# Reordering the attention loop of a fused attention and mixture-of-experts kernel, with the expert weights split inside it and the tiles' experts found by GpSimd

## The chip, the cores and the metric

The kernel runs on one core of a Trainium2 chip. The core has TensorE (matrix products into PSUM), VectorE, ScalarE and GpSimd (elementwise work), SyncE (issues DMAs), an on-chip memory called SBUF with 128 partitions, and PSUM, where TensorE writes.
## The reference

The input x is 32 sequences of 256 tokens with 128 features, all in float32. Layer 1 is attention with 16 heads of 8 features, causal, with projections and biases, added to x and normalised over the features. Layer 2 is a mixture of 8 experts, of which each token takes the best two:

```python
x = layernorm(x + attention(x, qkv_w, qkv_b, out_w, out_b))      # 32 x 256 x 128
xt = x.reshape(-1, 128)                                          # 8192 tokens
scores = softmax(xt @ Wg.T)                                      # 8 experts
w, idx = top_k(scores, 2);  w = w / (w.sum(-1, keepdims=True) + 1e-20)
h = silu(xt @ W1[e].T) * (xt @ W3[e].T)                          # 352 hidden, per expert e
y = sum over the two chosen e of  w_e * (h_e @ W2[e].T)
out = layernorm(x + y)
```

## The kernel before

The program has three blocks one after the other; between blocks all engines wait for one another.

**Attention.** A loop over sequences (b, 32 of them), written out in full and software-pipelined: in visit b the engines work on several sequences at once. A visit has four groups, g = 0 to 3, of four heads each. Every engine has its own copy of this loop in its own written-out order, and this order is what the change edits. In a group, TensorE does:

- `scores(sb, h)`: the products of queries and keys for four heads of a later sequence, six groups ahead, written to `ps_s`, closed by the causal mask (a bf16 product of an identity with a mask of -1e30, L536). They serve only to find the row maxima. They wait until the previous group's maxima are taken (`max_done`), since there is one `ps_s`.
- `products(b, g, half)`: the transposed scores of this sequence, two heads per half, into `ps_st` (L549). Each half waits for the exponentials of the half before it. The first of a visit also waits for the shift rows to land.
- in between, one other piece of work: group 0 the output projection of b-2 (`project`, L512) and the query and key products of b+3 (`split_products`, L480); groups 1 and 3 the weighted sums of the values (`weighted`, L566); group 2 the transposes of the shift (`turn_shift`, L519) and heads (`turn_heads`, L497) and the values of b+1 (`values`, L487); group 3 ends with the transpose of the divided heads (`turn_mixed`, L505).

Project, split, heads, values and mixed share one PSUM bank, `ps_m`; each waits until the one before it has been copied out.

VectorE takes row maxima from `ps_s` (`row_max`, two instructions of two heads each, L369), joins them in group 1 into the shift (`make_parts`), makes the low part of the split queries and keys (`take_low`, L360), adds the projection to the residual and the logits (`take_project`: L390, L392, then statistics), takes the reciprocal of the row sums (`take_sums`, L406) and does nine small steps of expert choice (`choose`, L422 to L433). ScalarE does the exponentials (L306) and the copies out of PSUM (`take_...`). GpSimd zeroes the masked part of the exponentials (L235), multiplies heads by reciprocals (L227) and adds residuals. SyncE in each visit waits for `take_low`, writes the split queries and keys to DRAM (L179), loads zeros, x, four shift rows (L193), then the split back in another layout (L200, L204), and at the end of the visit the transposed input of the visit four ahead (`load_xt`, L163), in a ring of four.

**Routing.** From the chosen experts of all 64 tiles of 128 tokens it counts the tokens per expert, gives each (token, choice) a place in 136 tiles sorted by expert, and lists for each place its token (`pairs`) and for each tile its expert (`expert_of`). VectorE does this as one chain (`chain` waits for each result). Meanwhile SyncE loads the expert weights W1, W3 (1,408 KB each) and W2; ScalarE copies W1 and W3 to a rounded high part (`w_high`), and VectorE subtracts for the low part (`w_low`); ScalarE scales the normalised rows, and SyncE stores them in eight transfers (L712) once the routing weights are in them (`weights_ready`).

**Experts and combine.** For each of the 136 tiles: GpSimd gathers its rows, TensorE multiplies them by that expert's weights, GpSimd scatters the result. Then the two results of each token are added and normalised.

The printed functions have the line numbers of the profile.

## Time and profile before

| | us |
|---|---|
| time, median of 3 runs | 1101.94 (1090.05 to 1118.15) |
| profiled execution, its own time | 1109.36 |
| its span, first to last instruction | 1107.6 |
| attention, from the start to about | 573 |
| routing, to about | 617 |
| experts, to about | 1070 |
| combine, to the end | 1107.6 |

| engine | busy us | share of the span |
|---|---|---|
| TensorE | 872.3 | 79% |
| VectorE | 631.4 | 57% |
| GpSimd | 553.8 | 50% |
| ScalarE | 488.4 | 44% |

The table of shares is a mean over stages that have different limits, so it doesn't say what a change in one stage is worth. For that, the stage's own stretch is read, then the timeline of one visit: what each engine does, how long it was idle before (in brackets, with what ended the idle time), and which of the waits comes last. Names in the rows: PE is TensorE, DVE VectorE, ACT ScalarE, POOL GpSimd, SPq the DMA issues of SyncE; `out<-in` are the program's names of what is written and read. A merged row has a count (x4) and its duration is that of the whole run.

### The profile page before, as it was taken

To read this page: it belongs to the slowest core of one execution; us is meant where nothing else is said; L and a number is where in the kernel's file an instruction comes from. 1 tells how busy PE (TensorE), PEld (TensorE's weight loads), DVE (VectorE), ACT (ScalarE), POOL (GpSimd) and SP (SyncE) were. 2 spreads that over 40 slices of the span, in tenths; PEclk is the share of its full clock that TensorE was granted. 3 is DMA by queue.
4 is the path that set the end of the run, shared out by engine and by line. 5 is a ranking of instruction groups with operands and counts; after the bars stand their busy time and mean duration, and the time that the engine had idled before them with its cause. 6 is when DMAs were issued, how large, how long until landed. Compare 5 with 4: busy or idle time off the path is not lost. (4 is left out here: it accounts for less than half of the span.)

```text
span 1107.6 us, 22568 instructions
## 1 busy us (share of the span) xinstructions
PE 872.3 (79%) x7657; PEld 651.9 (59%) x7658; DVE 631.4 (57%) x1758; ACT 488.4 (44%) x1150; POOL 553.8 (50%) x719
## 2 busy tenths in 40 slices
PE   4789888888889888888845387887787868777866
PEld 3455555555556555555522277777677767776832
DVE  4547777776766776777559444444443434343435
ACT  1345656665555665655648132322222222222337
POOL 5134544454444454445540456666565656665553
PEclk9578999998988999999956699889888879898889
DMA  4222333233323233323028211111111111111258
GB/s 150 94 77 89 106 107 120 96 107 99 103 94 101 89 103 111 116 84 102 13 106 185 53 34 45 41 44 41 39 44 42 44 36 45 41 41 39 39 192 281
DMA packets 71597, 93.98 MB, mean 85 GB/s; under 512 B 10336, under 2 KB 50016, under 8 KB 71232
## 3 DMA queue, kind: packets, MB, share of 16 engines
q1 hardware_dynamic: 62640, 74.21, 21.2%
q0 software_dynamic: 8704, 17.98, 5.9%
q8 instruction: 66, 1.08, 0.4%
q14 instruction: 43, 0.35, 0.1%
q10 hardware_dynamic: 144, 0.35, 0.1%
HBM read 56.26 MB, written 34.14 MB: 82 GB/s over the span
## 5 line engine op out<-in xcount | busy, mean ns | idle before, releaser
L369 DVE TENSOR_REDUCE neg_max<-ps_s 128x6 f32<-128x768 f32 x256 | 233.3, 953 | 144.3 <-PE ps_s L536 144.2
L235 POOL TENSOR_SCALAR_AFFINE_SELECT probs<-probs 128x512 f32<-128x512 f32 x256 | 162.1, 638 | 221.8 <-ACT probs L306 221.8
L306 ACT ACTIVATE probs<-ps_st 128x768 f32<-128x768 f32 x256 | 207.8, 812 | 145.2 <-PE ps_st L549 144.9
L1062 POOL DMA_INDIRECT picked_rows<-rows_out,pairs x136 | 134.4, 988 | 135.6 <-ACT rows_out L1085 110.1
L1081 ACT ACTIVATE act_a<-ps_a 128x352 f32<-128x352 f32 x136 | 63.7, 468 | 312.9 <-remote 140.6
L1055 POOL DMA_INDIRECT xg<-x_rows,pairs x136 | 132.1, 971 | 79.8 <-issue 41.1
L1119 DVE TENSOR_TENSOR x_low<-ps_xy,x_high 128x128 fp32r<-128x128 f32 x136 | 39.3, 289 | 207.7 <-ACT x_high L1089 142.1
L549 PE MATMUL ps_st<-dense 32*128 32x256 f32 (+1 forms) x1024 | 119.3, 312 | 28.8 <-ACT probs L306 22.0
L549 PEld LDWEIGHTS ps_st<-dense 32*128 32x128 f32 x1024 | 80.6, 194 | 90.5 <-ACT probs L306 60.1
L1190 PE MATMUL ps_xy<-w_sb,h_t 128*128 (+1 forms) x816 | 127.4, 297 | 1.0 <-ACT rows_out L1085 1.0
L1190 PEld LDWEIGHTS ps_xy<-w_sb,h_t 128*128 128x128 f32 (+1 forms) x816 | 119.4, 210 | 5.9 <-issue 5.9
L566 PE MATMUL ps_o<-probs,v_ext 128*32 128x256 f32 (+1 forms) x2048 | 117.9, 352 | 0.0
L1172 PE MATMUL ps_a<-w_high,x_high 128*128 x136 | 61.6, 453 | 65.0 <-issue 31.0
L1127 DVE TENSOR_TENSOR h<-act_a,ps_b 128x352 f32<-128x352 f32 x136 | 70.5, 519 | 51.0 <-remote 33.5
L536 PE MATMUL ps_s<-mask_bf,ident_bf 128*128 128x256 bf16 x512 | 86.2, 296 | 0.0
L1172 PE MATMUL ps_b<-w_high,x_high 128*128 x136 | 61.7, 454 | 28.3 <-DVE h L1127 24.0
L566 PEld LDWEIGHTS ps_o<-probs,v_ext 128*32 128x32 f32 x2048 | 56.0, 114 | 36.0 <-issue 6.0
L1133 DVE COPY h_t<-ps_h 128x384 f32<-128x384 f32 x136 | 75.1, 552 | 0.4 <-PE ps_h L1204 0.4
L1204 PE MATMUL ps_h<-cst,h 128*128 128x128 f32 x408 | 72.9, 291 | 0.0
L1172 PEld LDWEIGHTS ps_a<-w_high,x_high 128*128 128x128 f32 x136 | 28.9, 212 | 74.1 <-issue 74.1
L533 PE MATMUL ps_s<-dense 32*128 32x256 f32 (+1 forms) x1024 | 62.4, 321 | 11.4 <-DVE neg_max L369 8.8
L533 PEld LDWEIGHTS ps_s<-dense 32*128 32x128 f32 x1024 | 42.8, 202 | 42.5 <-issue 26.0
(181 smaller groups left out, 1477.4 us busy)
## 6 DMA issues: line engine op xcount, KB each, us to landing
dense_rows<-split SPq DMA_DIRECT2D x32, 512.0 KB, 2.7
dense<-dense_rows SPq DMA_DIRECT2D x64, 256.0 KB
dense<-dense_rows SPq DMA_DIRECT2D x64, 128.0 KB
pick<-picked_rows SPq DMA_DIRECT2D x16, 512.0 KB, 6.4
x_rows<-y_all SPq DMA_DIRECT2D x8, 520.0 KB, 7.4
xt_sb<-xt SPq DMA_DIRECT2D x32, 128.0 KB, 3.0
x_sb<-x SPq DMA_DIRECT2D x32, 128.0 KB, 2.4
out<-normal SPq DMA_DIRECT2D x16, 256.0 KB
```

Of the source, the lines that this page charges most:

```text
L235: last = pool.affine_select(out=part, in_=part, compare_op=ALU.is_ge, fill=0.0, base=0, pattern=[[0, 2 * BLOCKS], [1, P]], channel_multipl ...
L306: act.activation(probs[:, g, 2 * half:2 * half + 2, 0:L + P], ps_st[:, :, 0:L + P], ACT.Exp, scale=float(HEAD_DIM) ** -0.5).then_inc(exp_d ...
L369: last = v.tensor_reduce(out=neg_max[:, h * GROUP + j:h * GROUP + j + 2, :], in_=ps_s[:, j:j + 2, 0:L + P].rearrange("p b (c t) -> p b c t ...
L533: mm(out, dense[rows, p, h, 0, k * P:(k + 1) * P], dense[rows, p, h, 1, 0:(k + 1) * P], start=k == 1, stop=False)
L536: last = mm(ps_s[:, j, P:L + P], ident_bf[:], mask_bf[:], start=False, stop=True)
L549: last = mm(out, dense[rows, p, g, 1, k * P:(k + 1) * P], dense[rows, p, g, 0, k * P:L], start=True, stop=True)
L566: last = mm(ps_o[QUAD * j:QUAD * (j + 1), k * P:L], v_ext[:, b % 2, k, g * GROUP + j, at:at + QUAD], probs[:, g, j, 0:L] if k == 0 else pr ...
L1055: pool.indirect_dma_start(out=xg[:, s % ROWS_IN, :], out_offset=None, in_=x1_rows, in_offset=bass.IndirectOffsetOnAxis(ap=pairs[:, s, 0:1] ...
L1062: pool.indirect_dma_start(out=out_rows, out_offset=bass.IndirectOffsetOnAxis(ap=pairs[:, i, 1:2], axis=0), in_=rows_out[:, i % ROWS_OUT, : ...
L1133: v.tensor_copy(h_t[:, turn % TURNED_RING, :], ps_h[:, turn % 2, 0:len(CHUNKS) * P]).then_inc(h_taken, 1)
L1172: last = mm(out, x_part[:, i % X_RING, :], w_part[:, cols], start=j == 0, stop=j == PARTS - 1)
L1190: last = mm(y_rows_at(i), h_t[0:rows, old % TURNED_RING, c:c + P], w2[0:rows, bass.ds(expert[old] * D + j * EXPERTS * D, D)], start=(j == ...
```

## The change

Attention, order within a visit:

- TensorE: in each group, scores first, then the first half of the products, and only then the causal mask that closes the scores (now `causal`) and, in group 2, the transposes of the shift.
- VectorE: `row_max` is cut in two halves. In group 0 the additions of the projection stand between them, and its statistics (now `statistics`) behind the second. `take_sums` goes from group 3, behind the row maximum, to the end of group 2.
- ScalarE: in group 2 the first exponential goes ahead of the copy of the shift.
- SyncE: `load_xt(b + 4)` goes from the end of a visit to its beginning.

Attention, added: in visits 0 to 15 SyncE loads one piece of W1 or W3 (one expert, 128 x 352); one visit later ScalarE copies it to `w_high` in group 1 and VectorE subtracts for `w_low` in group 3. In visits 16 to 18 SyncE loads W2. The buffers of the weights are now allocated for the whole program.

Routing: the loads, copies and subtractions of the weights go. The tiles' experts (how many of the eight ends a place has passed) are found by GpSimd, in eight comparisons and three additions, beside VectorE's chain; VectorE only takes the minimum with 7.

```diff
@@ SyncE, attention
             for b in range(FIRST, LAST):
+                if has(b + 4) and b >= 0:
+                    load_xt(b + 4)
...
                     sp.dma_start(x_sb[:, b % 2, :, :], x_v[b]).then_inc(x_landed[b % 2], 16)
+                if 0 <= b < pieces:
+                    if b >= 2:
+                        sp.wait_ge(piece_low, b - 1)
+                    sp.dma_start(piece[:, b % 2, :], (w1, w3)[b // E][:, piece_at(b % E)]).then_inc(
+                        piece_landed[b % 2], 16)
+                if pieces <= b < pieces + len(w2_parts):
...
-                if has(b + 4) and b >= 0:
-                    load_xt(b + 4)
@@ ScalarE, attention
+                    if has(b):
+                        exponentials(b, g, 0)
                     if g == 2 and has(b + 1):
                         take_shift(b + 1)
-                    if has(b):
-                        exponentials(b, g, 0)
...
+                    if g == 1 and 0 <= b - 1 < pieces:
+                        wait_landed(act, piece_landed, b - 1)
+                        act.activation(kept["w_high"][:, piece_at(b - 1)], piece[:, (b - 1) % 2, :], ACT.Copy).then_inc(
+                            piece_high, 1)
@@ VectorE, attention
                     if has(sb_):
-                        row_max(sb_, h)
+                        row_max(sb_, h, 0)
                     if g == 0 and has(b - 2):
                         take_project(b - 2)
+                    if has(sb_):
+                        row_max(sb_, h, 1)
+                    if g == 0 and has(b - 2):
+                        statistics(b - 2)
...
-                    if g == 3 and has(b - 1):
-                        take_sums(b - 1)
                     for step in CHOICES[g]:
                         if has(b - 2):
                             choose(b - 2, step)
+                    if g == 2 and has(b - 1):
+                        take_sums(b - 1)
+                    if g == 3 and 0 <= b - 1 < pieces:
+                        dve.wait_ge(piece_high, b)
+                        at = piece_at(b - 1)
+                        v.tensor_tensor(kept["w_low"][:, at], piece[:, (b - 1) % 2, :],
+                                        kept["w_high"][:, at].bitcast(F32), ALU.subtract).then_inc(piece_low, 1)
@@ TensorE, attention
                     if has(sb_):
                         scores(sb_, h)
+                    if has(b):
+                        products(b, g, 0)
+                    if has(sb_):
+                        causal(sb_, h)
                     if g == 2 and has(b + 1):
                         turn_shift(b + 1)
-                    if has(b):
-                        products(b, g, 0)
@@ GpSimd, routing
+            pool.wait_ge(ends_ready, 1)
+            places_at = consts_at("iota")[:, 0:places]
+            for e in range(E):
+                last = pool.tensor_scalar(passed[:, e, :], places_at, ends[:, e:e + 1], None, ALU.is_ge)
+            last.then_inc(end_passed, 1)
...
+            pool.tensor_tensor(passed[:, 0:4, :], passed[:, 0:4, :], passed[:, 4:8, :], ALU.add).then_inc(end_passed, 1)
...
+            pool.tensor_tensor(passed[:, 0, :], passed[:, 0, :], passed[:, 1, :], ALU.add).then_inc(end_passed, 1)
@@ ScalarE, routing
-            for i, landed in enumerate(raw_landed):
-                act.wait_ge(landed, 16)
-                part = slice(i * WIDE, (i + 1) * WIDE)
-                act.activation(w_high[:, part], w_raw[:, part], ACT.Copy).then_inc(high_done, 1)
@@ VectorE, routing
-            for i in range(2):
-                dve.wait_ge(high_done, i + 1)
-                part = slice(i * WIDE, (i + 1) * WIDE)
-                v.tensor_tensor(w_low[:, part], w_raw[:, part], w_high[:, part].bitcast(F32), ALU.subtract)
-                take(turns - 2 + i)
...
-            chain(v.tensor_tensor(
...
-            chain(v.tensor_reduce(out=expert_f[:], in_=ge_end[:], axis=AX.X, op=ALU.add))
-            v.tensor_scalar(expert_of[:], expert_f[:], E - 1.0, None, ALU.min)
+            take(turns - 2)
+            take(turns - 1)
+            dve.wait_ge(end_passed, 4)
+            v.tensor_scalar(expert_of[:], passed[:, 0, :], E - 1.0, None, ALU.min)
```

## Rows read from the trace of the kernel before

**Rows 1.** Busy time of each engine by stretch, granted clock, DMA share, GB/s.

```profile
90.00:250.00 160.00, 140.20 (x1664) 92.09 (x1664) 120.63 (x308) 98.13 (x186) 78.40 (x132) 1.00 0.32 104
...
573.00:617.00 44.00, 14.90 (x161) 8.58 (x162) 42.66 (x79) 30.96 (x81) 6.07 (x4) 0.58 0.80 196
```

**Rows 2.** Timeline of VectorE, one reciprocal per visit: start us, duration us.

```profile
94.67 0.34 DVE L406 RECIPROCAL rsum<-raw 128x32 f32<-128x32 f32 x1
110.34 0.34 DVE L406 RECIPROCAL rsum<-raw 128x32 f32<-128x32 f32 x1
...
517.24 0.34 DVE L406 RECIPROCAL rsum<-raw 128x32 f32<-128x32 f32 x1
```

**Rows 3.** Stretches again: the longest interval between two of these marks.

```profile
318.47:339.81 21.34, 19.21 (x160) 11.95 (x157) 12.28 (x32) 9.79 (x18) 7.78 (x13) 0.66 0.33 108
```

**Rows 4.** Timeline of TensorE in an undisturbed visit; brackets: idle before, and releaser.

```profile
174.41 0.41 PE L505 MATMUL ps_m<-cst,heads 128*128 128x128 f32 x2 [0.49 <-POOL heads L227]
...
174.75 0.45 PE L533 MATMUL ps_s<-dense 32*128 32x256 f32 x8
...
175.13 0.61 PE L536 MATMUL ps_s<-mask_bf,ident_bf 128*128 128x256 bf16 x4
...
175.67 0.45 PE L549 MATMUL ps_st<-dense 32*128 32x256 f32 x4
...
176.05 0.73 PE L512 MATMUL ps_m<-wo_sb,heads_t 128*128 128x136 f32 x4
...
177.02 0.44 PE L549 MATMUL ps_st<-dense 32*128 32x256 f32 x4 [0.24 <-ACT probs L306]
...
178.07 1.13 PE L480 MATMUL ps_m<-xt_sb,wqkv_sb 128*128 128x256 f32 x4 [0.61 <-DVE choice L392]
```

**Rows 5.** Timeline of the other engines around the same visit.

```profile
173.61 0.65 POOL L227 TENSOR_TENSOR heads<-raw,rsum 128x256 f32<-128x256 f32 x1 [2.02 <-DVE rsum L406]
...
173.80 0.49 DVE L426 TENSOR_TENSOR hit_b<-hit_b,cst 128x16 f32<-128x16 f32 x1
...
175.78 1.82 DVE L369 TENSOR_REDUCE neg_max<-ps_s 128x6 f32<-128x768 f32 x2 [1.28 <-PE ps_s L536]
...
176.16 0.81 ACT L306 ACTIVATE probs<-ps_st 128x768 f32<-128x768 f32 x1 [0.92 <-PE ps_st L549]
...
177.85 0.17 DVE L392 TENSOR_TENSOR choice<-ps_m,choice 128x16 f32<-128x16 f32 x1
...
182.56 0.87 DVE L360 SCALAR_TENSOR_TENSOR split<-ps_m,bqk_sb,split 128x256 fp32r<-128x256 f32 x2
```

**Rows 6.** Timeline of SyncE's DMA issues ahead of the same visit.

```profile
167.79 0.33 SPq L179 DMA_DIRECT2D dense_rows<-split  x1
...
169.38 2.46 SPq L193 DMA_DIRECT2D dense<-shift_t  x4
...
174.98 0.59 SPq L163 DMA_DIRECT2D xt_sb<-xt  x1
```

**Rows 7.** DMA issues by tensor: KB each, median us to landing.

```profile
bv_columns_sb<-bv_columns SPq DMA_DIRECT2D x1, 64.0 KB, 2.1
...
bqk_sb<-bqk SPq DMA_DIRECT2D x1, 1.0 KB, 3.4
```

**Rows 8.** VectorE in routing: one group by line, then the timeline of its end.

```profile
L872 DVE TENSOR_TENSOR w_low<-w_raw,w_high 128x2816 fp32r<-128x2816 f32 x2 | 6.2, 3094 | 0.0
...
611.14 1.30 DVE L875 TENSOR_TENSOR ge_end<-cst,ends 128x1088 f32<-128x1088 f32 x1
...
613.79 0.23 DVE L879 TENSOR_SCALAR expert_of<-expert_f 128x136 int32<-128x136 f32 x1
...
616.36 0.30 DVE L894 SCALAR_TENSOR_TENSOR pairs<-row,empty 128x136 int32<-128x136 f32 x1
```

**Rows 9.** SyncE in routing: its issues, then its waits (total, times, longest).

```profile
590.96 17.13 SPq L712 DMA_DIRECT2D x_rows<-y_all  x8
...
SPq L638 <- DMA x_rows<-y_all: 5.6, 1, 5.6
```

More of the change, by code:

```diff
@@ L46, in attention @@
     FIRST, LAST = -3, n + 2
+    pieces = 2 * E
+    w2_parts = range(0, HIDDEN, P)
     spent = kept["spent"]
@@ L362, in take_low, with row_max @@
                 last.then_inc(split_taken, 1)
[L364 to L372 removed]
+            def row_max(b, h, half):
+                if half == 0:
+                    wait(dve, s_done, b, GROUPS, h)
+                    if h == 0:
+                        wait(dve, parts_ready, b - 1)
+                j = 2 * half
+                last = v.tensor_reduce(out=neg_max[:, h * GROUP + j:h * GROUP + j + 2, :],
+                                       in_=ps_s[:, j:j + 2, 0:L + P].rearrange("p b (c t) -> p b c t", t=P),
+                                       axis=AX.X, op=ALU.max, negate=True)
+                if half:
+                    last.then_inc(max_done, 1)
             def make_parts(b):
@@ L796, in _ @@
             chain(v.tensor_copy(needed[:], needed_i[:]))
-            chain(v.tensor_tensor_scan(ends[:], ones[:, 0:E], needed[:], 0.0, ALU.mult, ALU.add))
+            v.tensor_tensor_scan(ends[:], ones[:, 0:E], needed[:], 0.0, ALU.mult, ALU.add).then_inc(ends_ready, 1)
+            dve.wait_ge(ends_ready, 1)
             chain(v.tensor_tensor(starts[:], ends[:], needed[:], ALU.subtract))
```

60 lines of the change are left out of this document (27 added, 33 removed).

## The prediction

> **What bounds the kernel now.** I read the view by stretches first. Attention fills the first 573 us; in its undisturbed part TensorE is busy 140.20 of 160.00 us at full clock and every other engine is at 120.63 or less, so TensorE with its waits sets the pace there. In routing VectorE is busy 42.66 of 44.00 us, so there VectorE does [rows 1]. The expert and combine stages are not edited. Next I took one instruction that occurs once per visit of the attention loop as a clock hand: the reciprocal of the row sums. From 94.67 to 517.24 us lie 26 intervals, 422.57 us together, 16.25 on average, while an undisturbed one takes 110.34 - 94.67 = 15.67 [rows 2]. The 422.57 - 26 x 15.67 = 15.2 us above that are intervals in which the granted clock fell from 2.4 to 1.2 GHz for a time; the longest takes 21.34 us at a mean of 0.66 [rows 3]. Of an undisturbed interval TensorE is idle (160 - 140.20) / 160 x 15.67 = 1.94 us [rows 1]. The reader should see where: 0.49 before the turn of the heads (released by GpSimd), 0.24 before the second half of the transposed scores (by ScalarE), 0.61 before the split products (by VectorE) [rows 4]; the rest, some 0.6, is of the same kind as the second in the other groups.
>
> **TensorE's order, on one visit.** Time zero is the scores at 174.75. Before: scores 0, causal 0.38, first half of the transposed scores ("products") 0.92, project 1.30, second half 2.27, split 3.32 [rows 4]. So scores cost 0.38 of issue, causal 0.54, a half 0.38, project about 0.66 of its 0.73. After: scores 0, first half 0.38, causal 0.75, project 1.29, free at 1.95. The exponential starts 0.49 after its half (176.16 against 175.67) and takes 0.81 [rows 4, 5], so with 0.05 for the release the second half could go at 0.38 + 0.49 + 0.81 + 0.05 = 1.73: it goes at 1.95 without a wait, and 0.24 is gone. The same holds in the groups with weighted sums (0.86 long).
>
> **The split products.** The row maximum begins 0.11 after causal ends (175.78 against 175.67) and both halves take 1.82 [rows 4, 5]. Before, the projection is taken after both: the choice addition ends at 177.85 + 0.17 = 178.02 and the split goes 0.05 later. After, only one half lies ahead: 1.29 + 0.11 + 0.91 = 2.31, plus about 0.5 for the two additions, split at 2.86. That is 0.46 earlier, but TensorE is free at 2.32, so 0.54 of waiting remain: causal's own shift by 0.38 eats much of what halving gives. The other partner in this wait, the load of the transposed input, was issued at 174.98 [rows 6]; at 2.1 us to landing for 64 KB [rows 7] and more for its 128 KB it lands near the same 178. Issued a whole visit earlier, it is out of the way. Without that move the 0.46 could not be had.
>
> **The heads' turn.** The reciprocal stands behind a row maximum of 1.82; GpSimd's multiplication (0.65) waits for it, TensorE for that [rows 4, 5]. Moved ahead of this row maximum, it comes about 1.8 us earlier than needed to cover a wait of 0.49: gone. Its 0.34 goes into one of VectorE's gaps (1.28 idle before the row maximum at 175.78 [rows 5]). Late next is the shared bank: with exponentials ahead of the shift copy on ScalarE, the copy of the turned heads ends after TensorE's second half, and the values wait; I estimate 0.2.
>
> So 0.54 + 0.2 = 0.74 of 1.94 remain, and an interval takes 15.67 - 1.20 = 14.47. Adding issue pitches instead gives 14.1, the lower end.
>
> **What the weight pieces add in 16 visits.** ScalarE: one copy of 352 columns, under the 0.81 of an exponential with 768 [rows 5], after its last copy in group 1. VectorE: 352 columns of what takes 3.09 for 2816 [rows 8], 0.4 to 0.5, in the gap before the next row maximum. If that gap were gone it would cost its 0.5 in 16 visits, 8 us. SyncE: one more issue of 0.33 to 0.62 ahead of the four shift loads [rows 6], and its wait is for a piece subtracted one visit earlier, so nothing queued behind it (shift and dense loads) is held by the wait itself.
>
> **The shift loads' slack.** The low split ends at 182.56 + 0.87 [rows 5], 8.68 into the visit; by the new order at about 8.55. The write of the split follows, and the last shift issue starts 171.23 - 167.79 = 3.44 after that (169.38 plus three quarters of 2.46) [rows 6]. No row has the landing of 8 KB; neighbours are 2.1 (64 KB) and 3.4 (1 KB, at the start) [rows 7]. I take 2.1, a row amid other loads; 8.55 + 0.03 + 3.44 + 2.1 = 14.12. Before, it was needed at 15.67 + 0.92 = 16.59; now, with the products ahead of causal, at 14.47 + 0.38 = 14.85. The slack falls from over 2 us to 0.73, to 0.11 with a piece. At 3.4 the stall is 0.57, with a piece 1.19: 10 x 0.57 + 16 x 1.19 = 25 us. I take 0 and keep 0 to 25.
>
> **Attention's sum.** 26 x 14.47 = 376.2 against 422.6: 46. Low clock: in 160 us at full clock TensorE idled 12% [rows 1]; with 5% idle I expect most of the 15.2 to go and leave 3. That gives 43. Visits before this stretch: three at 1.2 at most; I take 3. The tail is a serial chain that the edits hardly touch: 0.
>
> **Routing.** VectorE loses the two subtractions, 6.2, and the comparison and sum, 613.79 - 611.14 = 2.65: together 8.8 of a stage that it bounds, ending at 616.36 + 0.30 = 616.66 [rows 8]. But the row stores come next: SyncE issues eight from 590.96 to 608.09 and then waits 5.6 for the last [rows 9], so they are done at 613.7. They cannot begin before the routing weights are there (590.96), and 8 x 520 KB in 22.7 us is 188 GB/s, the rate of the whole stretch (196) [rows 1]: transfers, not ScalarE's scaling, set them, so ScalarE's two copies give nothing. The gain is 616.66 - 613.7 = 3.0, not 8.8.
>
> GpSimd's eleven new instructions (about 0.65 each, as its multiplication of 256 columns [rows 5]: 7 us) have some 20 us until VectorE needs their sum. But they run beside VectorE's chain ahead of 590.96. In attention a VectorE instruction on 16 columns takes 0.17 at 177.85, but 0.49 at 173.80, where it ends as GpSimd's multiplication does, at 174.3 [rows 5]: it is held. Up to eleven such holds bound the cost at 0 to 4 us; I take 1.5, so routing gives 1.5 (from -1 to 3). The Trainium skill, GPSIMD Engine Reference, Specifications, says that GpSimd's SBUF interfaces are shared with VectorE, with contention for instructions with two SBUF inputs or in a two-port mode. The held multiplication agrees; were the rule to bite on every new instruction, routing would give -1, without it 3.
>
> **The sum.** 43 + 3 + 1.5 = 48. The profiled execution took 1109.36 (span 1107.6), 7.4 above the median of 1101.94. From its own time: 1061; from the median: 1054. Part of what this execution loses to low clock the median one probably doesn't lose, and can't give back, so I put it between, at 1057.
>
> **Rivals.** (1) A wait takes the place: the shift loads land 3.4 after issue, and 25 us come back: 1082. For it: slack is cut by 1.8 us and a transfer of 180 KB is put ahead of them. Against: 2.1 in nearer rows. (2) VectorE's row maxima become the bound. Causal ends 0.38 later in each of four groups; from scores to scores a group is 0.38 + 0.38 + 0.54 + 0.11 + 1.82 + 0.05 = 3.28, four are 13.1, plus 0.5 for the additions in between. VectorE's other work must fit into gaps of 1.4; if it doesn't, up to 0.38 x 4 = 1.5 per visit return, all that was won: 26 x 1.2 = 31, to 1088. Against: VectorE is busy only 120.63 of 160. (3) Slower: the clock. In the interval of 21.34 us, (1 - 0.66) / 0.5 x 21.34 = 14.5 us at 1.2 GHz cost 5.67, 0.39 per us [rows 2, 3]. If the new order of waits makes it fall more often, the change turns slower from some 45 / 0.39 = 115 us at 1.2 GHz in this loop (a mean clock under 0.85); at 0.75, 188 us cost 73: 1130. For it: falls follow idle spots, and some remain. Against: idle time falls by half. (4) The order on the engines doesn't matter and only routing gains: about 1098.
>
> **Chances.** Forecast 0.62 (1043 to 1072), better than it 0.05, rival 1 0.15, rival 2 0.11, rival 3 0.04, rival 4 0.03. What a measurement can tell from no change is about 2%, so faster means under 1080: forecast, better, and somewhat over half of rival 1, 0.76. Within: 0.20. Slower: 0.04. Low end: pitches instead of idle (26 x 0.37 = 10), no low clock left and routing's full 3, and the median run as base: 1036. High end: rival 1 with some of rival 2: 1085.
>
> **What would show it.** Right: reciprocals 14.3 to 14.7 apart, the second-half and heads waits gone, the split's wait near 0.5, routing ending some 2 us earlier with the store landing last. Wrong: a DMA or shift wait ahead of the first products of a visit (rival 1), scores released by row maxima in every group (2), a mean clock under 0.9 between the marks (3). A changed time in the experts would be none of this.

## The result

The changed kernel takes 1064.35 us (median of 10 runs, 1060.31 to 1070.07) against 1103.09 us (10 runs, 1090.05 to 1118.15): a ratio of 0.968, 95% interval 0.964 to 0.972. The forecast was 1057, in a range of 1036 to 1085. The sum came close, but two of its terms were far off, in opposite directions; and in the experiments one edit, to which the prediction gave no price of its own, cost more when undone than the whole change gains. Runs more than 1.5% above the fastest of their kernel are left out of the ratios, so this one isn't that of the two medians (0.965).

The profiled execution of the changed kernel took 1070.81 us, its span is 1069.0 (before: 1109.36 and 1107.6). I split both spans at the same marks: the reciprocals of [rows 2], the first instruction of routing, the first gather of the experts, the first statistics of combine.

| part of the span | before, us | after, us | gained | forecast |
|---|---|---|---|---|
| to the first mark | 94.7 | 81.5 | 13.2 | 3 |
| the 26 intervals | 422.6 | 399.1 | 23.4 | 43 |
| from the last mark to routing | 55.7 | 58.9 | -3.2 | 0 |
| routing | 44.7 | 44.0 | 0.8 | 1.5 |
| experts (not edited) | 452.0 | 446.8 | 5.3 | 0 |
| combine (not edited) | 37.9 | 38.8 | -0.9 | 0 |

In the experts the chip granted TensorE the lower clock (1.2 GHz) for 92 us after and 127 before. This stage isn't edited, and in the profiles of the experiments' kernels it takes 438.8 to 449.8, so I count its 5.3 as chance. Routing's 0.8 can't be told from chance either: the edited routing takes 44.0 here and 45.0 to 46.9 in the seven other profiles with the same routing; the routing of before takes 44.7 in all three of its own. The stretch from the last mark to routing takes 53.3 to 63.8 in the experiments' kernels, so the sign of its -3.2 says nothing.

The same mark as in [rows 2], from VectorE's timeline: the first, two neighbours without a piece (14.53 apart), the last.

```profile
81.46 0.35 DVE L434 RECIPROCAL rsum<-raw 128x32 f32<-128x32 f32 x1
...
390.53 0.35 DVE L434 RECIPROCAL rsum<-raw 128x32 f32<-128x32 f32 x1
...
405.06 0.35 DVE L434 RECIPROCAL rsum<-raw 128x32 f32<-128x32 f32 x1
...
480.60 0.35 DVE L434 RECIPROCAL rsum<-raw 128x32 f32<-128x32 f32 x1
```

Stretches of the changed kernel (start:end, length, then busy us of TensorE, its weight loads, VectorE, ScalarE and GpSimd, then granted clock, DMA share, GB/s): a stretch at full clock with weight pieces, one behind the last piece, the longest interval [rows 3], routing, and all 26 intervals.

```profile
90.00:170.00 80.00, 70.20 (x870) 46.25 (x866) 71.51 (x164) 52.66 (x102) 40.99 (x69) 1.00 0.36 117
360.00:450.00 90.00, 80.56 (x1016) 53.45 (x1016) 79.39 (x187) 58.38 (x110) 47.34 (x82) 1.00 0.35 113
264.39:283.91 19.52, 17.12 (x168) 11.10 (x164) 12.46 (x32) 10.08 (x20) 7.72 (x13) 0.74 0.35 113
539.51:583.46 43.95, 14.64 (x161) 8.54 (x162) 36.82 (x77) 26.50 (x79) 14.66 (x15) 0.58 0.52 98
81.46:480.60 399.14, 352.09 (x4268) 232.71 (x4264) 341.90 (x797) 254.09 (x483) 200.68 (x338) 0.97 0.36 118
```

Beside [rows 1] VectorE has gone from 120.63 of 160 us to 71.51 of 80: it is as busy as TensorE now. Its additions are small (one subtraction of 0.52 us in visits with a piece); the intervals are shorter, and two of its instructions are longer in most visits (below).

TensorE in an undisturbed visit of the changed kernel (start, duration, operation, in brackets the idle time before it and its releaser), to be read against [rows 4]:

```profile
392.65 0.45 PE L570 MATMUL ps_s<-dense 32*128 32x256 f32 x8
392.94 0.39 PE L588 MATMUL ps_st<-dense 32*128 32x256 f32 x4
...
394.26 0.44 PE L588 MATMUL ps_st<-dense 32*128 32x256 f32 x4
395.33 1.13 PE L517 MATMUL ps_m<-xt_sb,wqkv_sb 128*128 128x256 f32 x4 [0.63 <-DVE choice L418]
...
401.12 0.39 PE L556 MATMUL ps_o<-cst,parts 128*32 128x128 f32 x2 [0.28 <-DVE parts L408]
401.91 0.65 PE L534 MATMUL ps_m<-cst,out_t 128*128 128x128 f32 x4 [0.39 <-DVE split L384]
...
406.81 0.44 PE L542 MATMUL ps_m<-cst,heads 128*128 128x128 f32 x2
407.18 0.45 PE L570 MATMUL ps_s<-dense 32*128 32x256 f32 x8
```

The next visit's scores start at 407.18, so this interval is 14.53. The waits for the exponentials and for the heads are gone (394.26 and 406.81 have no bracket), and the split waits 0.63. New are 0.28 before the turn of the shifts (`turn_shift`, L556) and 0.39 before the turn of the output (`turn_heads`, L534). VectorE's timeline ahead of such a pair, with GpSimd's below it, tells where these come from:

```profile
166.47 0.18 DVE L402 TENSOR_TENSOR neg_max<-neg_max 128x16 f32<-128x16 f32 x1
166.68 0.64 DVE L406 CAST parts<-neg_max 128x32 fp32r<-128x32 f32 x1
167.35 0.67 DVE L408 TENSOR_TENSOR parts<-neg_max,parts 128x32 fp32r<-128x32 f32 x1
167.95 0.86 DVE L384 SCALAR_TENSOR_TENSOR split<-ps_m,bqk_sb,split 128x256 fp32r<-128x256 f32 x2
```

```profile
166.65 0.63 POOL L255 TENSOR_SCALAR_AFFINE_SELECT probs<-probs 128x512 f32<-128x512 f32 x1 [0.94 <-ACT probs L326]
167.25 0.72 POOL L268 TENSOR_TENSOR xb<-x_sb,bo_sb 128x256 f32<-128x256 f32 x1
```

The two instructions on 32 columns took 0.18 and 0.20 us in all 32 visits of the kernel before, where GpSimd idled beside them; here the first takes 0.63 to 0.67 in 28 visits of 32, the second 0.67 in 29. Each ends where GpSimd's does (167.32 beside 167.28, 168.02 beside 167.97).

With a weight piece an undisturbed interval is 14.83, not 14.53. SyncE's issues in such a visit, for [rows 6]:

```profile
168.84 0.33 SPq L191 DMA_DIRECT2D dense_rows<-split  x1
...
170.96 0.47 SPq L205 DMA_DIRECT2D piece<-w  x1
171.47 2.48 SPq L214 DMA_DIRECT2D dense<-shift_t  x4
```

TensorE's waits between the first and the last mark (in total, times, longest):

```profile
PE ps_m L517 <- DVE choice L418: 15.6, 25, 0.6
PE ps_m L534 <- DVE split L384: 9.8, 25, 0.4
PE ps_st L588 <- DMA dense<-shift_t: 9.3, 12, 1.6
PE ps_o L556 <- DVE parts L408: 7.2, 25, 0.3
```

The kernel before has no wait of the third kind: the first products of a visit now wait for the shift loads (rival 1, at part of its price). In routing the stores are what ends last, as forecast; for [rows 9], the issues and the wait for the last landing:

```profile
559.77 17.11 SPq L742 DMA_DIRECT2D x_rows<-y_all  x8
```

```profile
SPq L679 <- DMA x_rows<-y_all: 5.4, 1, 5.4
```

### The profile page after: what moved, and what is told of

Its sections match the earlier page's. It is cut to its first block and busy times, and to the rows that moved or that the text cites. A ratio compares the mean times of both kernels' runs of the same rounds, so it can differ in the third digit from the quotient of the medians.

```text
span 1069.0 us, 22619 instructions
## 1 busy us (share of the span) xinstructions
PE 836.6 (78%) x7657; PEld 631.4 (59%) x7658; DVE 664.3 (62%) x1770; ACT 487.9 (46%) x1164; POOL 561.4 (53%) x730
## 5 line engine op out<-in xcount | busy, mean ns | idle before, releaser
L1147 DVE TENSOR_TENSOR x_low<-ps_xy,x_high 128x128 fp32r<-128x128 f32 x136 | 39.1, 288 | 213.9 <-ACT x_high L1117 146.9
L588 PE MATMUL ps_st<-dense 32*128 32x256 f32 (+1 forms) x1024 | 113.6, 299 | 13.8 <-DMA dense<-shift_t 10.5
L1218 PEld LDWEIGHTS ps_xy<-w_sb,h_t 128*128 128x128 f32 (+1 forms) x816 | 117.2, 207 | 6.6 <-issue 6.5
L605 PE MATMUL ps_o<-probs,v_ext 128*32 128x256 f32 (+1 forms) x2048 | 115.6, 346 | 0.0
L588 PEld LDWEIGHTS ps_st<-dense 32*128 32x128 f32 x1024 | 80.9, 193 | 42.6 <-issue 19.1
L575 PE MATMUL ps_s<-mask_bf,ident_bf 128*128 128x256 bf16 x512 | 83.0, 287 | 0.0
```

Of the source, the lines that this page charges most:

```text
L575: last = mm(ps_s[:, j, P:L + P], ident_bf[:], mask_bf[:], start=False, stop=True)
L588: last = mm(out, dense[rows, p, g, 1, k * P:(k + 1) * P], dense[rows, p, g, 0, k * P:L], start=True, stop=True)
L605: last = mm(ps_o[QUAD * j:QUAD * (j + 1), k * P:L], v_ext[:, b % 2, k, g * GROUP + j, at:at + QUAD], probs[:, g, j, 0:L] if k == 0 else pr ...
L1218: last = mm(y_rows_at(i), h_t[0:rows, old % TURNED_RING, c:c + P], w2[0:rows, bass.ds(expert[old] * D + j * EXPERTS * D, D)], start=(j == ...
```

## The experiments

Beside each series of runs the kernel before ran too, with medians of 1095.7 to 1104.0 us. Ratios are to the kernel before in the same series; a difference in us between two series can be off by as much as these medians differ.

Two theories were compared in the first four. One: the order of attention carries the gain, and the weight pieces cost something through SyncE's queue, together with the low clock that follows stalls. The other: the pieces are free, and the low clock (the time at 1.2 GHz) is by chance.

**The order alone**: attention as changed without the pieces, routing and weights as before.

```diff
-                if 0 <= b < pieces:
-                    if b >= 2:
-                        sp.wait_ge(piece_low, b - 1)
-                    sp.dma_start(piece[:, b % 2, :], (w1, w3)[b // E][:, piece_at(b % E)]).then_inc(
-                        piece_landed[b % 2], 16)
...
-                    if g == 1 and 0 <= b - 1 < pieces:
...
-                    if g == 3 and 0 <= b - 1 < pieces:
...
```

> Only the new order in attention; the weights are loaded, copied and subtracted in routing as before, and VectorE finds the tiles' experts as before. If the order carries the gain: undisturbed intervals of 14.53 us in all visits (none of 14.82), routing of 44.7 us as before, total 1058 to 1064. If the weights and GpSimd carried it, the total stays near 1095 and intervals near 15.67.

Measured: 1050.79 us (4 runs), ratio 0.955 (0.948 to 0.961): better than the whole change by some 14 us. Its undisturbed intervals are 14.53; all 26 together, with what disturbs them:

```profile
83.10:470.50 387.40, 345.59 (x4268) 229.13 (x4267) 336.44 (x781) 249.43 (x469) 200.67 (x338) 0.99 0.34 112
```

**The rest alone**: pieces and GpSimd's part of routing, with the order of the kernel before on all engines in attention.

```diff
-                if has(b + 4) and b >= 0:
-                    load_xt(b + 4)
...
+                if has(b + 4) and b >= 0:
+                    load_xt(b + 4)
...
-                    if has(b):
-                        products(b, g, 0)
                     if has(sb_):
                         causal(sb_, h)
...
+                    if has(b):
+                        products(b, g, 0)
...
```

> Only the weight pieces in attention and the experts found by GpSimd; the order in attention as before. If the shift loads had over 2 us of slack in the old order, the pieces cost nothing there: intervals stay at 15.67, routing is 0 to 2 us shorter, total 1098 to 1104. If splitting the weights were itself what wins, 1075 or less.

Measured: 1126.37 us over 4 runs (1109.69 to 1138.38). Even the two shortest, 1109.69 and 1118.89, are over the median of the kernel before beside them (1104.02). No ratio is given: there is no gain, and a loss is likely, but two runs don't show it. TensorE's split products wait for the input's load (in total, times, longest; in the kernel before 13.5 us, 9 times):

```profile
PE ps_m L515 <- DMA xt_sb<-xt: 24.7, 15, 5.2
```

In either order a piece delays what stands behind it on SyncE: in the old order the input, in the new one the shifts.

**The pieces issued late**: the changed kernel with the piece behind the shift and dense loads.

```diff
-                if 0 <= b < pieces:
...
                 if has(b + 1):
...
                         sp.dma_start(dense[0::PARTS + 1, p, :, w, :].bitcast(F32), rows[:, :, s, :]).then_inc(
                             dense_landed[p], 16)
+                if 0 <= b < pieces:
...
```

> The change, but SyncE issues the weight piece after the shift and dense loads of its visit. If the pieces' 0.3 us a visit is the later shift loads: intervals with a piece fall from 14.82 to 14.53, no wait on the shift loads ahead of a visit's first products, 16 x 0.3 and some longer stalls, 5 to 8 us less than the change: 1056 to 1060. If it is ScalarE's copy and VectorE's subtraction: still 14.82, 1064.

Measured: 1053.9 us (6 runs), ratio 0.957 (0.952 to 0.962), 10 us under the changed kernel. Undisturbed visits with a piece are at 14.53 to 14.56 again, and the clock stays high through all 26 intervals:

```profile
81.00:463.40 382.40, 341.46 (x4268) 226.89 (x4264) 342.41 (x797) 254.02 (x483) 201.47 (x338) 1.00 0.39 124
```

This is the base for further runs, as its intervals are the cleanest. Against the order alone, in the same series (1050.79 us, 0.948 to 0.961), it gains nothing: even where the pieces disturb nothing, no gain from moving the weights into attention, or from giving the tiles' experts to GpSimd, is to be seen. The order carries what the change gains.

**GpSimd's comparisons later**: the changed kernel, GpSimd starting behind the routing weights, so that it can't hold VectorE ahead of them.

```diff
             pool.wait_ge(ends_ready, 1)
+            pool.wait_ge(weights_ready, 1)
```

> The change, but GpSimd starts to find the tiles' experts only when the routing weights are ready. If GpSimd's instructions hold VectorE's chain ahead of the row stores: the stores start 18.0 instead of 20.3 us into routing, and routing ends 2 us sooner, with the store landing last; total 1062. If the holds only move behind that point and VectorE becomes last there, routing stays at 44 us and the total at 1064.

Measured: 1063.79 us (6 runs), ratio 0.966 (0.961 to 0.972). Nothing gained. The stores begin 18.0 us into routing instead of 20.3, but the last lands 42.7 us into it (42.8), since the first seven land 3.0 us apart on average (561.80 to 579.89) instead of 2.8, and the stage takes 43.9 as in the changed kernel. Why they ran slower stays open; the same routing as in the changed kernel has them 2.8 to 3.2 us apart in other profiles. Their issues:

```profile
557.11 19.02 SPq L742 DMA_DIRECT2D x_rows<-y_all  x8
```

**The causal products first again** (on the base with late pieces).

```diff
+                    if has(sb_):
+                        causal(sb_, h)
+                    if g == 2 and has(b + 1):
+                        turn_shift(b + 1)
                     if has(b):
                         products(b, g, 0)
-                    if has(sb_):
-                        causal(sb_, h)
-                    if g == 2 and has(b + 1):
-                        turn_shift(b + 1)
```

> The same as e3_piece_late, but the causal products stand directly behind the scores again and the first half's products behind turn_shift, as in the kernel before. Theory (TensorE's waits for the exponentials set the interval, and the new place of the causal products is what hides them): each of the four steps waits for an exponential again, 0.2 to 0.3 us each, so the undisturbed interval between reciprocals goes from 14.53 to 15.3 to 15.6 us, the 26 intervals from 382 to about 400 us, attention from 521 to about 541 us, and the time from 1054 to about 1074 us; with the idle spots some low clock comes back to the loop, which may add 5 to 15 us more. Rival (VectorE, about 90% busy, sets the interval now, and any order of TensorE's that feeds it in time is as good): the interval stays within 0.15 us of 14.53 and the time within 6 us of 1054.

Measured: intervals of 14.63 or 14.64, without an exception, so 380.5 us for the 26, less than the base's 382.4. The waits for the exponentials are back, and no other wait of TensorE is left there. The stretch, the wait, and VectorE's two short instructions:

```profile
84.10:464.60 380.50, 357.10 (x4268) 234.85 (x4268) 308.60 (x796) 252.03 (x483) 203.88 (x339) 1.00 0.39 124
```

```profile
PE ps_st L588 <- ACT probs L326: 14.7, 52, 0.3
```

```profile
211.57 0.19 DVE L406 CAST parts<-neg_max 128x32 fp32r<-128x32 f32 x1
211.79 0.20 DVE L408 TENSOR_TENSOR parts<-neg_max,parts 128x32 fp32r<-128x32 f32 x1
```

So for the interval the theory fell and the rival held: undone alone, with the other moves in place, TensorE's order is worth 0.10 us a visit. With the causal products first, VectorE's maxima start earlier, its two short instructions don't run beside GpSimd's and aren't stretched, and the shift loads, needed later, are waited for no more. The run's time says less: 1063.93 us (4 runs, 1055.66 to 1069.89), ratio 0.969 (0.965 to 0.973), 10 over the base, which is more than the rival's 6 and less than the theory's 20, though attention took 521.5 us in the profile, as in the base (521.4). The profile is of the shortest of the four runs; its span is 4.3 longer than the base's, and the experts, which this edit doesn't touch, are 4.5 longer. Where the rest of the 10 us went isn't shown.

**The residual's addition later** (on the same base): GpSimd's 0.72 us moved away from VectorE's second short instruction.

```diff
-                    if g == 1 and has(b - 1):
+                    if g == 2 and has(b - 1):
                         wait_landed(pool, x_landed, b - 1)
```

> The same as e3_piece_late, but GpSimd adds the bias to the residual rows (128 x 256, 0.72 us) in the third step of a visit instead of the second, so that it doesn't run beside VectorE's make_parts. Theory (the waits of 0.29 us ahead of turn_shift and 0.39 us ahead of turn_heads, which were not expected, come from make_parts being stretched by GpSimd: its two operations took 0.64 and 0.67 us instead of 0.18 and 0.20): one of the two is short again, the wait ahead of turn_shift falls under 0.1 us, that ahead of turn_heads by 0.2 to 0.4 us, and the undisturbed interval goes from 14.53 to 14.1 to 14.3 us; 30 visits give 7 to 12 us, so 1042 to 1047 us. Rival (what is taken from VectorE in one step it loses in the next, where the addition then runs beside the choices; its queue is the bound): the interval stays at 14.45 to 14.6 us, the stretched operations are found at L418, and the time stays within 4 us of 1054.

Measured: 1047.69 us (4 runs), ratio 0.951 (0.946 to 0.956); intervals of 14.29, as the theory had it. The ratio's interval overlaps the base's (0.952 to 0.962), so it is the intervals that show the gain. The wait before the turn of the shifts is gone; that before the turn of the output stays, and a new one of 0.17 (4.3 us in the 26 intervals) stands once a visit before scores, for VectorE's row maxima. In VectorE's timeline the second short instruction is short in all 32 visits; the first still runs beside a selection of GpSimd (205.89, 0.64) and ends with it:

```profile
PE ps_m L534 <- DVE split L384: 10.0, 26, 0.4
```

```profile
205.92 0.64 DVE L406 CAST parts<-neg_max 128x32 fp32r<-128x32 f32 x1
206.60 0.20 DVE L408 TENSOR_TENSOR parts<-neg_max,parts 128x32 fp32r<-128x32 f32 x1
```

**The split's wait filled**: the changed kernel with four products that nobody reads in the place where TensorE waits for VectorE's choice.

```diff
+                    if g == 0 and has(b - 2) and has(b + 3):
+                        for _ in range(4):
+                            mm(ps_o[:, 0:224], ident_bf[:], mask_bf[:].rearrange("p j t -> p (j t)")[:, 0:224],
+                               start=True, stop=True)
                     if g == 0 and has(b + 3):
                         split_products(b + 3)
```

> The changed kernel with four more bf16 products of 224 columns ahead of each visit's split products, in the 0.62 us in which TensorE waits for VectorE's last choice; nobody reads their output. Theory (the granted clock falls where idle spots of TensorE add up in a bad visit, and the late shift loads are what adds the last one): with 0.4 us of the idle time of each visit filled, the low clock in the 26 intervals falls from 20.5 to under 8 us, the undisturbed intervals stay at 14.5 and 14.8 us, and the time goes from 1064 to about 1053 to 1058 us. Rival (the clock falls by what the engine does in the long run, or by chance, and not by these spots; more work then doesn't help): low clock of 15 to 30 us, the intervals longer by 0.1 to 0.2 us where the filling isn't hidden, and 1064 to 1070 us.

Measured: the low clock in the 26 intervals fell from 20.5 to 3.4 us, as the theory said; the time did not (1066.2 us, 4 runs, ratio 0.968, 0.963 to 0.972), as the rival said.

```profile
83.94:478.20 394.26, 357.56 (x4372) 236.26 (x4368) 342.87 (x796) 254.12 (x483) 201.40 (x338) 1.00 0.37 120
```

```profile
PE ps_st L588 <- DMA dense<-shift_t: 10.4, 14, 1.7
```

With the clock high the loop still takes 394.3 us, 4.9 less than the changed kernel's 399.1 and 11.9 more than the base's 382.4; its waits for the shift loads are 10.4. So most of what the early pieces cost remains without the low clock. How much the low clock is worth a pair of profiles doesn't settle: the kernel with GpSimd's comparisons later has the changed kernel's loop, and took 394.0 us with 13.7 us of low clock; the kernel with the shares early (next) has the base's loop, and took 385.0 with 6.8. By these four profiles the early pieces lengthen the loop by 9 to 17 us.

**The shares early** (on the same base): in routing VectorE works out the two experts' shares as soon as their exponentials are there (the seven instructions stood behind the cast to `at_low_bf`), and ScalarE scales all 64 row tiles before the first list.

```diff
-    ROWS_FIRST = tiles // 2
+    ROWS_FIRST = tiles
...
             chain(v.tensor_scalar(starts[:], starts[:], float(P), None, ALU.mult))
+            dve.wait_ge(exps_ready, 2)
+            chain(v.tensor_reduce(out=total[:], in_=expo[:], axis=AX.X, op=ALU.add))
...
             for e in range(E):
```

> The same as e3_piece_late, but in the routing the shares of the two experts are worked out as soon as their exponentials are there, instead of 20 us into the stage, and ScalarE scales all rows before it takes the first list. Theory (with the weights out of the stage its end is set by the eight row stores, which land 2.6 to 2.9 us apart back to back and can't start before the shares are ready): the first store goes out 9 to 10 us into the stage instead of 20, the last lands before VectorE is done at about 39 us, and the routing goes from 45.2 to 40 to 41 us: 1049 to 1050 us. Rival (the stores aren't the end but what stands behind VectorE's list, or the rows scaled in one go delay the first list): routing at 44 to 46 us and the time within 2 us of 1054.

Measured: 1050.25 us (4 runs), ratio 0.954 (0.950 to 0.959). Routing went from 45.2 to 39.0 us in the profile, well under the 44.0 to 46.9 of the others. The time is 3.7 under the base's, and the ratios' intervals overlap, so this gain rests on the stage's time. The first store goes out 9.5 us into the stage, and the last lands (560.27) before VectorE is done (564.25 + 0.30); the next block's first instruction of VectorE starts 0.33 behind that:

```profile
536.08 15.12 SPq L742 DMA_DIRECT2D x_rows<-y_all  x8
```

```profile
564.25 0.30 DVE L922 SCALAR_TENSOR_TENSOR pairs<-row,empty 128x136 int32<-128x136 f32 x1
564.88 0.17 DVE L1139 MEMSET h<- 128x32 f32 x3 [0.34 <-PEq L679]
```

**All three**: late pieces, the residual later, the shares early.

> The changed kernel with three edits together: pieces issued behind the shift and dense loads, the residual rows' addition in the third step, and the shares of the experts worked out early. Theory (three costs at three places: SyncE's queue, VectorE held by GpSimd in make_parts, and the row stores that start late): the gains add, intervals of 14.3 us, routing of 39 to 40 us, and 1054 - 6 - 4 to 6 = 1041 to 1044 us. Rival (two of them draw on the same spare time of VectorE, or the low clock takes back what one gives): 1046 to 1050 us.

Measured: 1037.9 us (6 runs, 1035.11 to 1043.53), ratio 0.944 (0.940 to 0.949): faster than both kernels, 26 us under the changed one. Undisturbed intervals are 14.29, routing 39.1 us. The gains add: by the ratios of the single edits 0.957 - 0.006 - 0.003 = 0.948 was to be expected, inside the interval. That the time is 3 us under the theory's best may be the series: the kernel before took 1099.0 us beside this one and 1104.0 beside the base.

**The rows back**, and **the sums back** (each on the base with late pieces): VectorE takes the projection behind both halves of the row maximum again; or the reciprocal in the fourth step again.

```diff
                         row_max(sb_, h, 0)
+                        row_max(sb_, h, 1)
                     if g == 0 and has(b - 2):
                         take_project(b - 2)
-                    if has(sb_):
-                        row_max(sb_, h, 1)
```

```diff
+                    if g == 3 and has(b - 1):
+                        take_sums(b - 1)
                     for step in CHOICES[g]:
                         if has(b - 2):
                             choose(b - 2, step)
-                    if g == 2 and has(b - 1):
-                        take_sums(b - 1)
```

> The same as e3_piece_late, but VectorE takes the projection behind both halves of the row maximum again, as in the kernel before. Theory (this is where the order's gain comes from: the split products wait for VectorE's choice addition, and half a row maximum less ahead of it is 0.46 us less of waiting, now that the causal order was seen to give only 0.10): the wait ahead of the split grows from 0.62 to about 1.1 us and the undisturbed interval from 14.53 to 14.9 to 15.1 us, 382 to about 394 us for the 26, and 1063 to 1068 us. Rival (VectorE has the same work in either order, and as it sets the interval the order within it gives little): 14.5 to 14.65 us, within 4 us of 1054.

> The same as e3_piece_late, but VectorE takes the reciprocal of the row sums in the fourth step again, behind that step's row maximum, as in the kernel before. Theory (the wait of 0.49 us ahead of the turn of the heads came from there): the wait for GpSimd's multiplication comes back, now instead of the 0.39 us for the split, and the undisturbed interval goes from 14.53 to 14.7 to 15.0 us, so 1058 to 1066 us. Rival (the reciprocal only changes its place in VectorE's queue and TensorE waits there for the split anyway): 14.5 to 14.6 us, within 4 us of 1054.

Measured: 1088.05 us (4 runs), ratio 0.988 (0.982 to 0.994); and 1081.85 us (4 runs), ratio 0.984 (0.979 to 0.990). Both lose most of the gain, each through the wait that was named, and each by more than was expected. In the first the undisturbed interval is 15.40: the split waits 1.49 us instead of 0.62, by half a row maximum more. Its 26 intervals took 422.4 us, 40.0 over the base's; 26 x 0.87 = 22.6 of this is the longer interval, and with the rest went 51.2 us of low clock, where the base had none. In the second it is 15.70: TensorE waits 1.12 us for GpSimd's product with the reciprocal. These waits between 85 and 460 us (in total, times, longest) of the first kernel and of the second, and the second's 26 intervals:

```profile
PE ps_m L515 <- DVE choice L418: 34.2, 23, 1.5
```

```profile
PE ps_m L542 <- POOL heads L247: 26.9, 24, 1.1
```

```profile
85.10:493.30 408.20, 340.26 (x4272) 226.04 (x4264) 347.57 (x796) 255.17 (x483) 204.98 (x338) 1.00 0.36 116
```

**The input's load back**: the order alone (the first experiment), but SyncE issues the load of the transposed input as the last of a visit again.

```diff
-                if has(b + 4) and b >= 0:
-                    load_xt(b + 4)
                 if has(b + 3):
...
+                if has(b + 4) and b >= 0:
+                    load_xt(b + 4)
```

> The same as e1_order_only (the new order of attention alone, no pieces of weights), but SyncE issues the load of the transposed input as the last of a visit again, as in the kernel before. Theory (the prediction's step that the 0.46 us of the split products could not be had without issuing this load a visit earlier; in the kernel before it went out 0.2 us into the visit in which it was needed, and 2.1 us or more pass until it lands): the split products wait for the load instead of for VectorE's choice, 0.3 to 0.7 us longer, so the undisturbed interval goes from 14.53 to 14.8 to 15.2 us and the time from 1051 to 1059 to 1070 us. Rival (in the new order SyncE's queue runs ahead of the visit, so the load lands before VectorE's choice in either place): intervals of 14.5 to 14.6 us, and a time within 4 us of 1051.

Measured: 1121.63 us (5 runs, 1118.04 to 1126.95), ratio 1.023 (1.018 to 1.028): 71 us more than the order alone, and slower than the kernel before. The direction was the theory's, its size was far beyond. The 26 intervals; TensorE's wait for the load between 85 and 460 us; two neighbouring splits on TensorE; and the issues on SyncE between them:

```profile
86.00:539.10 453.10, 380.32 (x4272) 251.41 (x4268) 321.42 (x782) 250.88 (x469) 201.61 (x338) 0.88 0.29 96
```

```profile
PE ps_m L495 <- DMA xt_sb<-xt: 51.5, 22, 3.7
```

```profile
213.49 1.10 PE L495 MATMUL ps_m<-xt_sb,wqkv_sb 128*128 128x256 f32 x4 [1.69 <-DMA xt_sb<-xt]
...
229.77 1.10 PE L495 MATMUL ps_m<-xt_sb,wqkv_sb 128*128 128x256 f32 x4 [1.93 <-DMA xt_sb<-xt]
```

```profile
219.82 0.33 SPq L186 DMA_DIRECT2D dense_rows<-split  x1
...
221.41 2.46 SPq L200 DMA_DIRECT2D dense<-shift_t  x4
...
226.68 0.59 SPq L170 DMA_DIRECT2D xt_sb<-xt  x1
```

Here is a cycle: the split products at 213.49 lead, through the split's copies and 6.33 us later, to the row write (219.82). Behind it on SyncE stand the zeros, the residual, the shift and dense loads and then the input's load (6.86 later, 226.68), which lands 2.95 later (229.63) and releases the next split products (229.77). That is 16.28 us for this turn, 3.4 us of them at the low clock. In all 26 turns the next split starts 0.14 after the landing, so the cycle sets every visit. The other turns take 16.1 to 19.8: a leg is longer where the clock falls (from the split products to the row write some 6.5 us at full clock, 7.4 in many turns with low clock, of which the 26 intervals have 112.6 us), where the queue holds the issue longer (6.6 to 8.0), or where the load lands late (up to 4.4). So the 71 us are the cycle together with the low clock that went with it; the two weren't separated. In the kernel before the same cycle read, from the issues of two visits, 183.46 - 178.07 = 5.39 from split to row write, 191.00 - 183.46 = 7.54 to the input's load, and TensorE's next split at 194.12 waited 0.99 for it: 16.05 us around, beside an undisturbed interval of 15.67. The kernel before was at the edge of this cycle: 7 of its 26 splits waited for the load, 7.4 us together.

## Why the prediction was right or wrong

The time, its direction and the range held; the sum did so partly by luck, because errors offset each other. The loop gave 20 us less than forecast; 10 us more than forecast ahead of the first mark and 5 in the unedited experts made up for most of it.

- **Interval 14.47.** Measured 14.53 without a piece. Of its parts, the split's wait (0.54 forecast, 0.62 measured), the heads' wait gone and the values' wait (0.2 forecast, 0.12 measured) are right; the waits of 0.28 and 0.39 before the two turns are not in the working. They come from VectorE's two short instructions, 0.64 and 0.67 instead of 0.18 and 0.20 beside GpSimd; moving one addition on GpSimd took one of them away and 0.24 of the interval with it. The step "an interval takes 15.67 - 1.20" had room for them only since TensorE's busy time per interval fell too, from 13.73 to 80.56 / 90.00 x 14.53 = 13.01: for the same 4268 instructions. This goes with the causal products' place: with them first again it is 357.10 / 26 = 13.73 as before. Why isn't shown.
- **The exponentials' wait, 0.24 in each group.** The step said that putting the products ahead of the causal ones removes it. It does (with the causal products first they come back, 14.7 us in 26 visits), but undoing it lengthens the interval by 0.10, not by the 0.8 that the step took out (0.24 and the rest of some 0.6). What is won on TensorE is given to VectorE, whose maxima start later: a mild form of rival 2. The argument against that rival, that VectorE is busy only 120.63 of 160, failed: it is busy 71.51 of 80 after the change.
- **The split's 0.46 and the heads' 0.49.** Right in place, too small in price. Undone alone they cost 0.87 and 1.17 per interval; I take it that TensorE arrives earlier when the other waits are gone. These two moves on VectorE, with the input's load, carry the gain.
- **The input's load.** The step "without that move the 0.46 could not be had" had the right sign, yet undoing the move costs 71 us in the new order. The prediction compared one landing with one choice; it didn't follow the load's issue back to the split products of the visit before.
- **The shift loads' slack.** This step failed: "I take 0" for the pieces. In a visit whose scores start 14.84 before 113.71, at 98.87, the row write goes out at 108.40, 9.53 into the visit instead of 8.58. The stretched pair of instructions explains 0.93 of the 0.95. From there to the last shift issue 4.05 (forecast 3.44 with 0.62 for the piece), and 1.75 to land (2.1 taken). The loads land 15.33 into the visit, where 14.74 was forecast and 14.85 the limit. Each piece costs 0.30 by that, and more where the loads land late (up to 2.9 us instead of 1.74): 9 to 17 us in the loop by the profiles, 10 in the measured time. The kept range of 0 to 25 had it.
- **The low clock, "leave 3".** 20.5 us at 1.2 GHz remained in the loop (30.7 before), 8 us of lost time at the 0.39 per us of rival 3, where 3 were left. So this is the smaller part of the 20 that the loop missed. Of the experiments' nine kernels without early pieces six have 0 to 7 us at 1.2 GHz there, the others 13.7, 51.2 and 112.6.
- **"Earlier visits: three at 1.2".** 13.2 us came where 3 were taken. This error offset half of the loop's. The low clock ahead of the mark also fell, from 44.4 us to 17.1, but it is not the main cause: the kernels of the experiments with the new order, or most of it, reach the mark at 80.9 to 87.2 us, those without any low clock ahead of it at 82.6 to 85.1, and the old order with the pieces at 95.9, with none either. So the order shortens these early visits too, which the sum left out.
- **Routing.** The mechanism is right: the row stores land last, and the weights' 8.8 us from VectorE give almost nothing (0.8, forecast 1.5; by the other profiles, from 44.0 to 46.9, no gain is shown). GpSimd's comparisons held VectorE by 2.3 us ahead of the stores (one instruction took 1.81 instead of 0.69, another 0.98 instead of 0.42), in the range of 0 to 4. The Trainium skill's GPSIMD Engine Reference, Specifications (SBUF interfaces shared with VectorE) names such a contention. The trace agrees, unevenly: eight comparisons cost the instructions beside them at most 0.2 us each, the first addition, with two inputs of 544 columns and 1.38 us, cost 1.1 in one. The remark "transfers, not ScalarE's scaling, set them" held for the stores' pace: with all scaling ahead of the lists the eight still took 24.2 us from the first issue to the last landing, against 22.5 in the changed kernel. What the step took as given is their start, which the shares set, late by their place in VectorE's list; worked out early, they gave 6.1 us of routing.

## What to carry to other kernels

Follow each DMA that a loop waits for back to its issue, through everything that stands ahead of it in the issuing engine's queue, to the loop's own instruction of one turn earlier: that sum is a bound on the turn, and an issue put into the queue, or moved in it, changes the bound at once. Price a set of moves by undoing each alone from the final order: here three moves were worth 28 to 71 us each in that way, and the whole order 53, so such prices don't add up. When an engine's waits are removed, look at the next engine's shortest instructions beside GpSimd's, since that is where a quarter of a microsecond per turn was lost unseen.

## What was not expected of the hardware

- VectorE's two instructions on 32 columns take 0.18 or some 0.64 us, 0.20 or 0.67, and hardly anything between (0.42 to 0.57 once in a kernel): short in all 32 visits where GpSimd idles beside them (the kernel before, the causal products first), long in some 28 where it works beside them (the changed kernel).
- The low clock doesn't follow the share of time in which TensorE idles. The kernel with the sums back idled 68 of 408 us, in regular waits of at most 1.1, and had no low clock in its 26 intervals; the changed kernel idled 47 of 399 and had 20.5. Irregular stalls went with it in two kernels, up to 1.6 us for the shift loads in the changed kernel (20.5 us of low clock) and up to 3.7 for the input's load with that load back (112.6). But the kernel with the rows back waits a regular 1.5 in each visit and had 51.2, and the one with all three edits stalls in its 26 intervals for at most 0.7 and had 13.7. What brings the clock down was not settled.
- Four loads of 8 KB land together 1.73 to 1.76 us after the last is issued, in most visits, and up to 3.6 in the others. Late landings come in visits with a piece and in visits without one; their cause isn't shown.
